# Another order of scan and second mixture, with products, key rows and a difference of maxima on GpSimd

**Trace summary.** One profiled execution on the slowest core, in us unless ns is written; L12 is line 12 of the kernel. 1 busy time (PEld: TensorE's weight loads), 2 busy tenths in 40 slices (PEclk: granted clock), 3 DMA queues, 4 the chain that ended last, 5 costly groups with the idle time before them and its releaser, 6 DMA issues.

```text
span 543.6 us, 9140 instructions
## 1 busy us (share of the span) xinstructions
PE 382.1 (70%) x3252; PEld 263.9 (49%) x3252; DVE 357.7 (66%) x886; ACT 197.4 (36%) x397; POOL 238.4 (44%) x215
## 2 busy tenths in 40 slices
PE   1369898999968693128999999910176585585687
PEld 1246676777746562014666666600033453453545
DVE  5987975877768646985333333327779779769753
ACT  4015444544543462102333333310035245255252
POOL 5878676858781923556794220047051040010000
PEclk9979999999998986557999999975568788788799
DMA  6688455566371001511442221021001000000000
GB/s 229 212 257 259 143 177 176 175 195 210 109 242 43 21 1 58 182 32 42 124 145 69 60 59 51 30 77 52 5 11 30 1 19 1 1 20 1 1 20 20
DMA packets 39675, 48.40 MB, mean 89 GB/s; under 512 B 3056, under 2 KB 31600, under 8 KB 39632
## 3 DMA queue, kind: packets, MB, share of 16 engines
q1 hardware_dynamic: 37760, 42.70, 24.6%
q0 software_dynamic: 1872, 5.11, 3.5%
HBM read 34.31 MB, written 13.50 MB: 88 GB/s over the span
## 4 chain that ended last, share of the span: by engine, by line
PE 40%; DVE 32%; issue 11%; DMA 8%; POOL 4%; ACT 3%; SPq 1%; POOLq 0%; DVEq 0%; ACTq 0%
DVE nmx L961 4%; PE dve_b L1444 3%; PE act_b L1499 2%; PE act_b L1501 2%; DMA stack_rows<-misc 2%; PE dve_b L1473 2%; PE act_b L1444 2%; DMA region<-stack_rows 2%; PE act_b L1518 2%; DVE we L1312 2%; PE turn_b L1444 2%; DVE work L943 2%; DVE we L1364 2%; PE act_b L1730 2%; PE act_b L1731 2%
## 5 line engine op out<-in xcount | busy, mean ns | idle before, releaser
L961 DVE TENSOR_REDUCE nmx<-dve_b 128x2 bf16<-128x512 f32 (+1 forms) x96 | 59.9, 678 | 5.6 <-PE dve_b L1474 5.3
L664 POOL TENSOR_TENSOR krstd<-kvar,const 128x2 f32<-128x2 f32 x8 | 5.7, 707 | 118.4 <-DVE kvar L1325 103.9
L719 ACT ACTIVATE probs<-act_b 128x512 f32<-128x512 f32 x96 | 50.7, 602 | 10.0 <-PE act_b L1503 10.0
L552 POOL TENSOR_TENSOR we<-stage,we 128x1024 f16<-128x1024 f32 x24 | 53.1, 2214 | 2.0
L1473 PE MATMUL dve_b<-region 128*128 128x128 f16 (+1 forms) x256 | 38.0, 258 | 14.1 <-DMA region<-stack_rows 11.4
L641 POOL DMA_INDIRECT vcols<-token_rows,index x23 | 23.4, 1016 | 44.0 <-PE turn_b L1696 23.2
L1230 DVE TENSOR_TENSOR probs<-turn_b,probs 128x512 f16<-128x512 f32 x23 | 15.9, 692 | 36.6 <-ACT probs L825 36.6
L1501 PE MATMUL act_b<-nmR,pick 128*128 128x256 bf16 (+1 forms) x256 | 38.2, 253 | 0.0
L1499 PE MATMUL act_b<-region 128*128 128x256 f16 (+1 forms) x128 | 37.7, 335 | 0.4 <-ACT probs L719 0.4
L1226 DVE SCALAR_TENSOR_TENSOR probs<-dve_b,probs 128x512 f32<-128x512 f32 x23 | 15.9, 691 | 29.6 <-PE dve_b L1711 29.6
L550 POOL TENSOR_SCALAR stage<-stage 128x1024 f32<-128x1024 f32 (+2 forms) x36 | 35.2, 978 | 0.0
(11 more groups left out here) (245 smaller groups left out, 1131.2 us busy)
## 6 DMA issues: line engine op xcount, KB each, us to landing
stage<-in_weights SPq DMA_DIRECT2D x24, 512.0 KB, 4.8
stage<-in_weights SPq DMA_DIRECT2D x11, 384.0 KB, 3.4
stack_rows<-misc SPq DMA_DIRECT2D x8, 512.0 KB, 3.2
stack_rows<-misc SPq DMA_DIRECT2D x16, 256.0 KB, 3.5
region<-stack_rows SPq DMA_DIRECT2D x16, 256.0 KB, 3.2
region<-stack_rows SPq DMA_DIRECT2D x32, 128.0 KB, 3.8
expert_rows<-probs SPq DMA_DIRECT2D x23, 128.0 KB, 2.2
xres<-in_x SPq DMA_DIRECT2D x4, 256.0 KB, 6.1
```

The lines of the kernel that those rows point to most:

```text
L552: pool.tensor_tensor(low, s, high, ALU.subtract).then_inc(w_ready, 1)
L719: act.activation(probs[:, k % 6, :], act_b(name)[:], ACT.Exp, scale=SCORE_DOWN).then_inc(act_used.sem, 1)
L961: dve.tensor_reduce(nmx[h][:, t, h0:h0 + nh], dve_b(name)[:].rearrange("p (h n) -> p h n", h=nh), X, ALU.max, negate=True).then_inc(dve_us ...
```

**Old kernel.**

- time, median of 3 runs: 545.82 us (542.59 to 549.43)
- the profiled execution: time, span: 545.43 us, 543.6 us
- granted TensorE clock, mean: 0.868
- busy: PE, DVE, ACT, POOL: 382.1, 357.7, 197.4, 238.4 us
- from 420 to 450 us: PE, DVE, ACT, POOL busy, clock: 22.64, 23.28, 10.87, 5.88 us, 0.81
- from 450 to 480 us: PE, DVE, ACT, POOL busy, clock: 17.97, 24.34, 11.30, 0.70 us, 0.77

**Task.**

```python
def _wkv(w, u, k, v):            # per feature, over the tokens
    def step(carry, kv_t):
        p, q, o = carry
        kt, vt = kv_t
        no = maximum(o, u + kt)
        A, E = exp(o - no), exp(u + kt - no)
        y = (A * p + E * vt) / (A * q + E)
        no2 = maximum(w + o, kt)
        A2, E2 = exp(w + o - no2), exp(kt - no2)
        return ((A2 * p + E2 * vt, A2 * q + E2, no2), y)
    ...

def _L1_ffn_ref(x, ...):         # 8 experts, hidden 128, two chosen for each token
    scores = sigmoid(xf @ gate_w.T)
    top_scores, sel_idx = top_k(scores, 2)
    for k in range(2):
        xs = xf * top_scores[:, k][:, None]
        h = silu(xs @ w1) * (xs @ w3)            # of each expert
        routed += onehot(sel_idx[:, k]) * h @ w2
    shared = silu(xf @ ws1.T) * (xf @ ws3.T) @ ws2.T
    return shared + routed

x = x + _L0_xattn_ref(_layernorm(x), ctx_2048, ctx_2048)
x = x + _L0_ffn_ref(_layernorm(x), ...)          # attention and the first mixture
x = x + _L1_xattn_ref(4, 256, 256, w, u, _layernorm(x), ctx_2048)   # _wkv
x = x + _L1_ffn_ref(_layernorm(x), ...)          # the second mixture
```

**Patch.** The loop of scan and second mixture is ordered anew. Keys, exponents and exponentials of batch c + 1 are made in turn c, both chunks, each with its own buffers (`Chunk`). The subtraction running maximum minus output's maximum, the key rows of batches 1 to 3, and the product of gate and up go to GpSimd; for batches 0 to 2 ScalarE copies up, scaled, out of PSUM, and for the last batch VectorE still does up times gate. Hidden rows and the third weight matrix stay float32 (one product in place of three with float16 halves, and no low halves); that weight is loaded once without a split. The PSUM banks of the loop are dealt into rings of their own (2, 4, 1) and one bank for the down product.

```diff
-UNITS += [("b", 768 * k, 768) for k in range(9)]
+UNITS += [("b", 768 * k, 768) for k in range(W2 // 768)]
+        back_turn, back_act, back_one, back_last = (
...
+                (turn_b.banks, act_b.banks + dve_b.banks[2:], dve_b.banks[:1], turn_b.banks), back_events()))
+        mix_b = dve_b.banks[1]
 # SyncE
+                if k == 0:
+                    sp.dma_start(w2, w_d[:, FIRST_COL["b"] + W2:FIRST_COL["b"] + B_COLS]).then_inc(w2_loaded, 16)
 # GpSimd
+            def key_values(b):
+                pool.wait_ge(back_rstd.sem, back_rstd.at(f"ln3{b}"))
+                for t in range(TT):
+                    ins = pool.tensor_scalar(backs[b].kx[:, t, :], backs[b].x[:, t, :], kmv[:, 0, t, 0:1], krstd[:, 0, t:t + 1], ALU.subtract, ALU.mult)
+            def back_product(b, t, c):
...
+                pool.wait_ge(back_act.used.sem, back_act.used.at(name))
+                pool.tensor_tensor(h, h, sgC[i % SG][:, 0:n * P], ALU.mult).then_inc(back_hid.sem, 1)
+            def wkv_rest_of(b, c):
+                pool.wait_ge(wkv_in.sem, wkv_in.at(f"{b}{c}"))
+                o = chunks[c]
+                pool.tensor_tensor(o.ex[:, 2, 1], o.omax[:, 0:TOK], o.onew, ALU.subtract).then_inc(wkv_rest.sem, 1)
+            back_root("ln30")
+            for c in range(DC):
+                wkv_rest_of(0, c)
+            for c in batches:
+                old, nxt = c - 1, c + 1
+                mix = c > 0
+                if nxt < BATCH:
+                    third_rows(nxt)
+                if mix:
+                    for i in range(3):
+                        back_product(old, 0, i)
+                if nxt < BATCH:
+                    back_root(f"ln3{nxt}")
+                    key_values(nxt)
+                if mix:
+                    back_product(old, 1, 0)
+                    back_product(old, 1, 1)
+                if nxt + 1 < BATCH:
+                    gather_results(nxt + 1)
+                if mix:
+                    back_product(old, 1, 2)
+                if nxt < BATCH:
+                    wkv_rest_of(nxt, 0)
+                back_root(f"ln4{c}")
+                if nxt < BATCH:
+                    wkv_rest_of(nxt, 1)
 # ScalarE, turn c: router, then gate and up of (0,0), (0,1), (0,2), hidden (0,0), gate and up (1,0),
 # hidden (0,1), gate and up (1,1), hidden (0,2), (1,0), gate and up (1,2),
 # Exp (c+1, 0), hidden (1,1), Exp (c+1, 1), hidden (1,2), the turned rows of c
+                    ins = act.activation(backs[b].h1[:, t, e * P:(e + 1) * P], back_act(name)[:, r], ACT.Copy, scale=s)
 # VectorE
-                done(dve.tensor_tensor(ex[:, 0], omax[:, 0:TOK], onew, ALU.subtract))
...
-                done(dve.tensor_tensor(nd[:, 1], nd[:, 1], ex[:, 2], ALU.add))
-                done(dve.tensor_tensor(nd[:, 0], nd[:, 0], ev[:, 0], ALU.add))
+                done(dve.tensor_tensor(nd, nd, ex[:, 0], ALU.add))
             for c in range(BATCH + 1):
+                    wkv_scan(new, 0)
+                    back_logits(old)
+                    wkv_out(new, 0)
+                    back_scores(old)
+                    wkv_quotient(new, 0)
+                    wkv_norm(nxt)
+                    wkv_scan(new, 1)
+                    third_sum(new, 0)
+                    wkv_out(new, 1)
+                    wkv_quotient(new, 1)
+                    wkv_exponents(nxt, 0)
+                    third_sum(new, 1)
+                    last_stats(new)
+                    wkv_exponents(nxt, 1)
+                    last_rows(new)
...
+                    last_sum(old)
 # TensorE
+                for e in range(e0, e0 + n):
+                    ins = pe.matmul(mix_b[:, t * DIM:(t + 1) * DIM], backs[b].m[:, t, e, :], w2[:, e * DIM:(e + 1) * DIM], start=(e == 0), stop=(e == NE1 - 1))
             for c in range(BATCH + 1):
+                    logits(f"gl{old}", backs[old].x4T, A_GW, back_one)
+                    for i in range(3):
+                        back_gate_up(old, 0, i)
                     back_hidden(old, 0, 0)
                     wkv_out_rows(new, 0)
+                    back_gate_up(old, 1, 0)
+                    back_hidden(old, 0, 1)
+                    back_down(old, 0, 0)
+                    wkv_keys(nxt, 0)
+                    wkv_keys(nxt, 1)
+                    back_gate_up(old, 1, 1)
                     wkv_out_rows(new, 1)
+                    back_hidden(old, 0, 2)
+                    back_down(old, 0, 1)
+                    back_down(old, 0, 2)
+                    back_hidden(old, 1, 0)
+                    back_gate_up(old, 1, 2)
+                    back_hidden(old, 1, 1)
+                    back_down(old, 1, 0)
+                    back_hidden(old, 1, 2)
+                    back_down(old, 1, 1)
+                    back_down(old, 1, 2)
+                    turn_rows(f"x4{new}", backs[new].x4n, back_turn)
```

More of the change, by code:

```diff
@@ L166, in ring_events, with gate_order, back_events @@
             act.append(f"Y{k - 1}")
+    return turn, act, dve
+def gate_order(b):
+    order = ["g00", "u00", "g01", "u01", "g02", "u02", "00", "g10", "u10", "01", "g11", "u11", "02", "10", "g12", "u12", "11", "12"]
+    return [f"m{n[:-2]}{b}{n[-2:]}" for n in order if n[0] != "u" or b < BATCH - 1]
+def back_events():
+    turn = ["kT00", "kT01"]
+    act, one = [], []
     for c in range(BATCH + 1):
-        old, new = c - 1, c
+        old, new, nxt = c - 1, c, c + 1
+        if old >= 0:
+            one.append(f"gl{old}")
+            act += gate_order(old)
         if new < BATCH:
[L170 to L181, removed]
+            one += [f"yT{new}0", f"yT{new}1"]
+            if nxt < BATCH:
+                turn += [f"kT{nxt}0", f"kT{nxt}1"]
             turn.append(f"x4{new}")
-            dve.append(f"yT{new}1")
-        if c:
-            dve.append(f"md{old}")
+    return turn, act, one, [f"mu{BATCH - 1}{t}{i}" for t in range(TT) for i in range(3)]
     return turn, act, dve
@@ L219, in kernel_body @@
         region = sb("region", [P, 2 * B_COLS], F16)
-        wb = [region[:, s * B_COLS:(s + 1) * B_COLS] for s in range(2)]
+        wb = [region[:, s * W2:(s + 1) * W2] for s in range(2)]
+        w2 = region[:, 2 * W2:].bitcast(F32)
         w_at = {"a": wa, "e": we, "b": wb}
@@ L326, in kernel_body, with __init__ @@
         wf = [we[i][:].bitcast(F32) for i in range(2)]
+        class Chunk:
+            def __init__(self, c):
+                a = wf[c]
+                self.ex = a[:, 0:2048].rearrange("p (k s n) -> p k s n", k=4, s=2)
+                self.onew = self.ex[:, 0, 0]
+                self.omax = a[:, 2048:2305]
+                self.pq = a[:, 2305:2819].rearrange("p (k n) -> p k n", k=2)
+                self.nd = self.pq[:, :, 0:TOK]
+                self.y = self.nd[:, 0]
         class Back:
@@ L330, in __init__ @@
                 a = wf[b % 2]
[L331 to L343, removed]
+                self.h1 = a[:, 2820:5124].rearrange("p (t n) -> p t n", t=TT)
+                self.m = a[:, 5124:7428].rearrange("p (t e n) -> p t e n", t=TT, e=NE1)
+                self.x4T = a[:, 7428:7940].bitcast(F16).rearrange("p (s c n) -> p s c n", s=2, c=DC)
+                self.x4n = a[:, 7940:8452].rearrange("p (t n) -> p t n", t=TT)
+                self.kx = a[:, 8452:8964].rearrange("p (t n) -> p t n", t=TT)
+                g = 8964 + 1024 * (b // 2)
                 self.gy = a[:, g:g + 1024].rearrange("p (t k n) -> p t k n", t=TT, k=2)
                 self.x = xres[:, b]
+        chunks = [Chunk(c) for c in range(DC)]
         backs = [Back(b) for b in range(BATCH)]
-        sgC = wf[0][:, 10500:11524].rearrange("p (k n) -> p k n", k=2)
+        SG = 4
+        sgC = [wf[i % 2][:, 11012 + 512 * (i // 2):11524 + 512 * (i // 2)] for i in range(SG)]
         kstats = sb("kstats", [P, TT, 6])
@@ L413, in kernel_body @@
         x3_ready = signal("x3_ready", range(1, BATCH))
[L414 to L417, removed]
-        wkv_exp = signal("wkv_exp", [f"{b}{c}" for b in batches for c in range(DC)])
-        back_highs = signal("back_highs", [n for c in range(BATCH + 1) for n in
-                                           [f"m{c - 1}{t}{i}" for t in range(TT) for i in range(3)] * (c > 0) + [f"x4{c}"] * (c < BATCH)])
+        roots = [f"ln3{b}" if k == 3 else f"ln4{b}" for k, b in [(3, 0)] + [x for b in batches for x in ([(3, b + 1)] if b + 1 < BATCH else []) + [(4, b)]]]
+        back_var = signal("back_var", roots)
+        back_rstd = signal("back_rstd", roots)
+        key_rows = signal("key_rows", batches)
+        back_rows = signal("back_rows", [f"{k}{b}" for b in batches for k in ("y0", "y1", "x4")])
+        wkv_in = signal("wkv_in", [f"{b}{c}" for b in batches for c in range(DC)], 2)
+        wkv_rest = signal("wkv_rest", [f"{b}{c}" for b in batches for c in range(DC)])
+        wkv_exp = signal("wkv_exp", [f"{b}{c}" for b in batches for c in range(DC)])
+        back_high = signal("back_high", batches)
```

(139 more changed lines are left out.)

210 lines of the change are left out of this document (75 added, 135 removed).

**Predicted.** The prediction took the order of scan and mixture, no full engine, to bound the last third: periods of about 32 us for 40.4, 8 to 9 us less each, 26 us over three, from 545 to 519 us, range 507 to 533.

**After the run.** The edit saved 3.4% of the run time.

The changed kernel took 527.47 us (median of 4 runs, 526.36 to 528.62) against 545.57 us before (median of 4, one run more than in the table above): a ratio of 0.966, 95% interval 0.960 to 0.973. The forecast was 519 us, 507 to 533.

What follows compares the result with a forecast made beforehand.

Steps and rivals of the forecast that it cites:

- That the order sets the period, and not a full engine: Last third, scan beside second mixture: no engine full; order gives a period of 31 us, about 32 with collisions and clock.
- the first term: Second scan's turned rows come some 18 us into a period; about 13 us of work stand behind them.
- The three periods: Periods of scan and mixture in the last third: 8 to 9 us less for each of three, 26 us.
- The relief of VectorE as the source of the gain: VectorE in a period: about 10 us removed, busy time falls from about 32 to 23 to 26 us.
- The loads forecast for the other two engines: Per period: ScalarE gains eighteen copies, 5 us, and ends near 19 us; GpSimd ends near 20 us.
- Fewer table loads: ScalarE: Exp and Silu no longer alternate, so about three table loads of 1.28 us a batch go.
- the first scan and the last mixture stay about equal: Ends of the last third, outside the three periods: no change in time expected.
- the way to no gain: Longer chain through ScalarE, GpSimd, TensorE, float32 at half clock: period near 40 us, time 545 us; chance within 2% 0.07.

**Why the prediction was right, and where its sum was short.**

**The main cause of the gain is the order: keys, exponents and exponentials of a batch are made one batch ahead.** With that put back into the batch's own turn the kernel took 539.98 us against 527.47, and the three periods in which a scan and a mixture run together took 110.4 us against 96.7 (121.3 before the change). Made ahead, the exponents no longer stand between a mixture's products and its hidden turns (whose PSUM bank one of them had to free), nor ahead of the scan whose turned rows TensorE must have before it can finish the mixture: TensorE's waits for VectorE fell from 13.3 to 1.4 us in the second period. TensorE's granted clock in that period rose with it, from 0.83 to 0.94. The 13.7 us are rather an upper figure: the run that put the steps back placed them ahead of the mixture's scores, where the kernel before had neither chunk's, and in its second period it made GpSimd's sums run beside the first scan. Its third period, without those sums, gave back 5.0 of 9.9 us.

**That the order sets the period, and not a full engine: right in size, only in part in its path.** The forecast put the second scan's turned rows 18 us into a period with 13 us of work behind them, 31 to 32 in all. In the second period of the trace they come after 19.1 us (TensorE's turn at 461.1, the period's start at 442.0), with 11.2 us behind, 30.3 in all. But the scan was not what set the 19.1 us: its quotient was done 16.0 us into the period, and TensorE came to the turn 3.1 us later, in its own program order. From its first hidden turn on, 9.1 us into the period, TensorE was busy for 18.9 of the 21.2 us left, and for 25.7 us of the whole 30.3. So TensorE was close to full, and that the first term agreed is in part luck.

**The three periods: 26 us less were forecast, 24.6 came.** Here too luck helped: the first period was 5.3 us longer than the 32 us forecast, and the other two (30.3 and 29.1 us) together 4.6 shorter, with a granted clock of 0.94 where 0.8 was allowed for.

**The relief of VectorE as the source of the gain: a smaller part than its place in the argument said.** VectorE did fall from 33.9 to 24.5 us in the second period, inside the 23 to 26 forecast. But with 8.8 us of idle work a period put back the kernel took 536.0 us, and 7.8 of 24.6 us of the periods came back, with three quarters of the relief undone. The products and key rows are even better on VectorE: with these two handed back to it the kernel took 519.56 us. The loads forecast for the other two engines came out lower or held in one period only: ScalarE was busy for 17.2, 17.4 and 15.0 us where 19 was forecast, GpSimd for 22.3, 12.3 and 7.4 where 20 was.

**Fewer table loads: counted, and a real part.** The forecast saw three loads of 1.28 us go in each batch; four went (six to two in each period). Two extra Exp steps a period, which bring them back, took the kernel to 533.59 us. The parts overlap: 13.7 us for the exponents, 7.1 for the table loads and 7.8 for VectorE's load make more than 24.6. What the hidden rows in float32 (no low halves on VectorE) and the new rings of PSUM banks gave by themselves was not tried.

**The step that failed: "the first scan and the last mixture stay about equal", with nothing counted ahead of them.** The first scan did stay equal (34.3 us against 34.1). For the last mixture and for what lies ahead the sum had no term, and three costs fell there, 7.6 us together.

- The new load of 1152 KB for the third weights stands in the queue ahead of the last units of the other weights, and so ahead of the gathers of the first mixture's blocks: 3.1 us, which went from that part when the load was queued behind those units (525.59 us for the kernel).
- The last mixture, where TensorE is 87% busy, is 1.8 us longer, and TensorE is busy for 1.7 us more in it. The traces put this on the float32 down product; it was not tried alone. That product shows as 36 instructions of 256 columns that start 0.216 us apart, 7.8 us a batch; the 54 with float16 halves started 0.109 us apart, 5.9 us (granted clock 0.98 and 1.00).
- The last part starts another 2.7 us later: the first gather of the first mixture's rows begins at 238.9 us against 236.2 before.

```profile
236.17 2.11 POOL L641 DMA_INDIRECT vcols<-token_rows,index  x1 [10.69 <-DVE index L1121]
```

It began at 238.4 to 240.2 us in the traces of all seven variants of the changed kernel too. Between the two traces 1.1 us of it is there by 46 us and most of the rest arises between 157 and 177 us, in the attention layers. What of this comes from the change, and how much the kernel before varies there, was not tried; this stays open.

**One size inside the loop was off as well: the first period, 37.3 us where 32 was forecast.** GpSimd works in program order, and four gathers of 1.2 us each stood ahead of the last product, the difference of the maxima and the root for the next rows; ScalarE's Exp waited 3.5 us for that difference. With the gathers moved up the period took 31.3 us, and the first turn 2.4 us more, where they now stood (525.28 us for the kernel). With the difference alone back on VectorE, out of the way of the gathers, the first period took 33.7 us and the kernel 525.30 us. So this step, which the change moved to GpSimd, costs 3.6 us in the trace of the first period where it is; the times of the two kernels overlap.

**What the forecast named as the way to no gain** was a period held near 40 us by the longer chain through ScalarE, GpSimd and TensorE. Only the first period shows a piece of it.

**What to carry to other kernels.**

Where two chains share the engines, look for what the engine with the longest instruction stream waits for in one period, and make those operands a period ahead: undoing that cost 13.7 us here, and giving VectorE, the busiest engine of these periods, most of its load back cost 7.8. Test "this engine is the limit" by adding idle work to it, and look where the idle work stands. Before handing small steps to an engine that is mostly idle, read what stands ahead of them in its program order, DMA issues included, and which other engine waits for them.

**What the runs showed of the hardware.**

A scan on VectorE took longer beside GpSimd's products. The same scan of two SBUF operands, without and with a product running on GpSimd (two from 451.76, 2.40 us together), in the changed kernel:

```profile
443.28 0.67 DVE L1393 TENSOR_TENSOR_SCAN we<-we 128x256 f32<-128x256 f32 x1
...
452.23 1.69 DVE L1393 TENSOR_TENSOR_SCAN we<-we 128x256 f32<-128x256 f32 x1
```

With the products on VectorE the mean of this scan is 666 ns in the second period, against 1179 ns. The Trainium skill says in "GPSIMD Engine Reference", section "Key points", that GpSimd shares its SBUF interfaces with VectorE and contends with instructions that have two SBUF inputs; this case's trace agrees, with 1.0 us for this meeting. The scan just ahead, whose last 0.5 us fell beside the first of these products, took 0.69 us and shows none of it.

A tensor_scalar of 128x256 on GpSimd took 1.54 us with two operands of one value a partition (the key rows, mean of six, some beside VectorE's work), and 0.61 us with one such operand and a constant (mean of twelve).
